# Attention scores on 32 rows of TensorE, the negated maximum added per head in PSUM, and one normalisation for two groups

## The chip, the cores and the metric

The kernel runs on all eight cores of one Trainium2 chip, each core with its own share of the batch and without any exchange between them. The metric is the device time in microseconds of the slowest core, as a median over runs.

## What is computed

One block of a gated cross-attention network, on x of 32 x 64 x 256. Each core takes 4 of the 32 batch entries.

```
# per batch entry; x: (64 channels, 256 positions); c: the context, same shape
xn = layernorm(x)                                  # over the 256 positions
q, k, v = Wq xn + bq, Wk c + bk, Wv c + bv         # 8 heads of 8 channels
q, k = rotary(q), rotary(k)
p = softmax(q k^T / sqrt(8))                       # per head, 256 x 256
x = x + tanh(g_xattn) * (Wo (p v) + bo)
xn = layernorm(x)
w = softmax over the two best of 8 experts (xn Wg)
x = x + tanh(g_ffn) * sum_e w_e * (silu(xn W1_e^T) * (xn W2_e^T)) W3_e^T     # 176 hidden units each
```

## The kernel before

Each core has 4 batch entries, laid out as two pairs (`PAIRS = 2`) of 2 x 64 channels on the 128 partitions, with 256 positions in the free dimension. The program is written by hand: every engine has its own list of instructions, whose order is the order of the source, and semaphores carry all dependences. There is no scheduler. Fp32 products that need accuracy are split into a rounded part and a rest (`hi`, `lo`), both fp32r.

**The attention.** A pair has 16 heads (2 entries x 8), taken in groups of `GH = 4`; a core has `GROUPS = 8` groups, so 32 heads. For a group n:

- `stack_k` and `stack_q` (TensorE) multiply a selection matrix `sel_r` with `kq_hi` and `kq_lo`, so that each of the 4 heads has a block of 32 rows: its 8 channels as rounded part, rest and a repetition, which makes one product out of the three that the split needs. The result is in `stk_bank`.
- ScalarE copies q to `qS` (`copy_q`) and k, once per head, to `kM` (`mask_k`): a tile of 128 rows in which only the 32 rows of that head are not zero (and rows of ones). All matrix products so run over 128 rows, and the mask separates the heads.
- `score(n, h)` gives scores with query positions on partitions in `s_bank`, two products of 256 columns; `row_max` (VectorE) takes the negated maximum of each row.
- After four heads, `split_max` (two VectorE operations) writes the four maxima as two bf16 parts into `mpl`, `add_max(n)` (TensorE) adds them to the stacked q in `stk_bank`, and `copy_qm` (ScalarE) copies the result to `qM`. With the rows of ones in `kM`, `score_t(n, h)` then gives transposed scores, with the maximum already subtracted, in `st_bank`.
- `expo` (ScalarE) takes the exponential into `probs`; `weigh(n, s)` (TensorE) multiplies with v and a column of ones, each head in its own 32 columns of the array, into `pv_bank`; `normalise` (VectorE, four steps) transposes, takes the reciprocal of the sum, multiplies and transposes back into `att`.

**The order.** TensorE runs a group's scores while it runs the transposed scores of the group before; its list per group is in the loop `for n in range(3, last)` of `build`. `project_out(p)` multiplies with Wo; `turn_x2(0)` and `up(0, ...)` begin the expert layer of pair 0 while the last group is still being weighed. From there to the end come the expert products (`up`, `turn_h`, `down`), with VectorE choosing the experts (`choose`, `route`) and forming the gated units (`glu_u`, `glu_v`). GpSimd splits the expert weights meanwhile.

The instructions of the attention on TensorE are L295 (`stack_k`), L304 (`stack_q`), L316 (`score`), L326 (`add_max`), L338 (`score_t`), L352 (`weigh`) and L361 (`project_out`). On ScalarE they are L587 (`copy_q`), L593 (`mask_k`), L604 (`copy_qm`), L610 (`expo`), L580 (`copy_v`); on VectorE L765 (`row_max`), L776 and L779 (`split_max`), L786 to L796 (`normalise`).

## Time and profile before

| | us |
|---|---|
| median of 3 runs (slowest core) | 93.02 (92.83 to 93.74) |
| span of the profiled execution, slowest core | 91.3 |
| spans of the eight cores in it | 88.1 to 91.3 |
| busy: TensorE / VectorE / ScalarE / GpSimd | 77.0 / 70.5 / 51.9 / 46.0 |
| attention, from the first stacking to the end of the split of x2 for pair 0 | 14.8 to 59.0 |

The span runs from the first to the last instruction of a core; the time of a run also holds what lies around it. Of the profiled execution only the span is given; the median of the runs is 1.7 us above it. All times within the profile are counted from the start of the span. Busy shares are averages over stages with different limits, so the working below looks at one group of the attention.

### The profile page before, as it was taken

How to read it: one execution, taken by the hardware profiler on the slowest of the kernel's cores; microseconds unless marked ns; L12 is line 12 of the kernel's file. 1: busy time of each engine (PE TensorE's matmuls, PEld its weight loads, DVE VectorE, ACT ScalarE, POOL GpSimd, SP SyncE). 2: the span in 40 equal slices, each digit the busy share in tenths (PEclk: the TensorE clock that was granted, in tenths of full speed). 3: DMA queues.
4: the chain of work that ended last, by engine and by line, in shares of the span. 5: the costliest groups of instructions: out<-in, count | busy, mean ns of one | idle time of the engine just before them, and what ended most of it. 6: DMA issues, size and time to landing. Idle time of an engine off the chain costs nothing.

```text
span 91.3 us, 1667 instructions; the slowest of 8 cores (88.1 to 91.3 us)
## 1 busy us (share of the span) xinstructions
PE 77.0 (84%) x548; PEld 60.0 (66%) x549; DVE 70.5 (77%) x170; ACT 51.9 (57%) x115; POOL 46.0 (50%) x53
## 2 busy tenths in 40 slices
PE   4941999677979496987989899999999999999970
PEld 1321887646947273755757455587888999999960
DVE  5329893498598989999998977899999778759420
ACT  6590692795799397896989956823203441034300
POOL 7537359389999999999910004991008400000000
PEclk9997557997599999999999999999999999999999
DMA  1698980000035545555510000000000000001001
GB/s 50 141 243 249 310 288 20 0 0 0 0 67 127 151 148 154 158 158 157 124 42 0 0 0 0 7 0 0 0 0 0 7 0 0 0 0 57 4 0 57
DMA packets 3463, 6.20 MB, mean 68 GB/s; under 512 B 512, under 2 KB 1664, under 8 KB 3456
## 3 DMA queue, kind: packets, MB, share of 16 engines
q1 hardware_dynamic: 3456, 6.11, 24.1%
q8 instruction: 4, 0.07, 0.3%
q14 instruction: 3, 0.02, 0.1%
HBM read 5.85 MB, written 0.26 MB: 67 GB/s over the span
## 4 chain that ended last, share of the span: by engine, by line
PE 45%; DVE 32%; issue 7%; ACT 6%; DMA 4%; POOL 1%; SPq 1%; ACTq 0%; DVEq 0%; POOLq 0%
DVE negm L765 7%; DVE mpl L776 6%; PE s_bank L316 5%; PE pv_bank L423 4%; PE aux L423 4%; PE s_bank L376 4%; PE stk_bank L376 4%; PE st_bank L338 4%; DVE mpl L779 4%; DMA xt<-in_x_dram 4%; PE pv_bank L352 4%; PE st_bank L264 3%; ACT kM L593 2%; ACT probs L610 2%; PE st_bank L413 2%
## 5 line engine op out<-in xcount | busy, mean ns | idle before, releaser
L765 DVE TENSOR_REDUCE negm<-s_bank 128x2 f32<-128x512 f32 x32 | 21.5, 682 | 5.0 <-PE s_bank L316 4.5
L610 ACT ACTIVATE probs<-st_bank 128x512 f32<-128x512 f32 x32 | 18.4, 594 | 3.7 <-PE st_bank L338 3.3
L316 PE MATMUL s_bank<-kM,qS 128*128 128x256 f32 x64 | 14.2, 308 | 1.8 <-DVE negm L765 0.8
L338 PE MATMUL st_bank<-qM,kM 128*128 128x256 f32 x64 | 14.8, 321 | 0.6 <-ACT probs L610 0.6
L338 PEld LDWEIGHTS st_bank<-qM,kM 128*128 128x128 f32 x64 | 10.2, 202 | 6.3 <-issue 3.8
L992 POOL TENSOR_TENSOR wup_lo<-w_raw,wup_hi 128x704 fp32r<-128x704 f32 (+1 forms) x8 | 13.7, 1711 | 0.7
L593 ACT ACTIVATE kM<-stk_bank 24x256 fp32r<-24x256 f32 x32 | 11.9, 372 | 2.5 <-PE stk_bank L295 1.9
L316 PEld LDWEIGHTS s_bank<-kM,qS 128*128 128x128 f32 x64 | 10.2, 199 | 3.2 <-ACT kM L593 2.4
L965 POOL TENSOR_SCALAR veps<-mv 128x1 f32<-128x1 f32 x4 | 1.0, 242 | 19.8 <-DVE mv L808 16.3
L352 PE MATMUL pv_bank<-probs,vE 128*32 128x256 f32 x128 | 10.0, 390 | 0.0
L635 ACT ACTIVATE hT_hi<-st_bank 128x512 fp32r<-128x512 f32 (+1 forms) x6 | 3.4, 563 | 7.5 <-PE st_bank L413 7.5
L999 POOL TENSOR_TENSOR wdn_lo<-w_raw,wdn_hi 128x704 fp32r<-128x704 f32 x4 | 6.9, 1718 | 0.3
L990 POOL TENSOR_SCALAR wup_hi<-w_raw 128x704 fp32r<-128x704 f32 (+1 forms) x8 | 6.3, 792 | 0.0
L264 PE MATMUL st_bank<-xn,wp 128*128 128x256 f32 x8 | 3.2, 522 | 3.3 <-DVE xn L728 3.3
L776 DVE CAST mpl<-negm 128x8 bf16<-128x8 f32 x8 | 5.9, 732 | 0.1
L326 PE MATMUL stk_bank<-ident_b,mpl 128*128 128x128 bf16 x16 | 2.3, 224 | 4.1 <-DVE mpl L779 4.1
L604 ACT ACTIVATE qM<-stk_bank 128x256 fp32r<-128x256 f32 x8 | 3.1, 383 | 3.5 <-PE stk_bank L326 3.4
L873 DVE TENSOR_TENSOR hT_lo<-st_bank,hT_hi 128x512 fp32r<-128x512 f32 (+1 forms) x6 | 3.8, 640 | 1.2 <-ACT hT_hi L635 1.2
L326 PEld LDWEIGHTS stk_bank<-ident_b,mpl 128*128 128x128 bf16 x16 | 0.9, 97 | 5.8 <-DVE mpl L779 5.3
L264 PEld LDWEIGHTS st_bank<-xn,wp 128*128 128x128 f32 x8 | 1.8, 256 | 3.9 <-issue 3.7
L566 ACT ACTIVATE sel_r<-cst 32x512 fp32r<-32x512 f32 x4 | 2.5, 627 | 3.3 <-DMA cst<-in_table_c_dram 3.2
L628 ACT ACTIVATE rot_a<-s_bank 128x352 f32<-128x352 f32 x4 | 1.8, 459 | 4.4 <-PE s_bank L376 4.4
(123 smaller groups left out, 194.0 us busy)
## 6 DMA issues: line engine op xcount, KB each, us to landing
w_raw<-in_w_up_dram SPq DMA_DIRECT2D x6, 352.0 KB, 3.5
w_raw<-in_w_down_dram SPq DMA_DIRECT2D x4, 352.0 KB, 3.1
w_raw<-in_w_up_dram SPq DMA_DIRECT2D x2, 356.0 KB, 6.8
cst<-in_table_c_dram SPq DMA_DIRECT2D x1, 324.0 KB, 5.9
tab<-in_table_a_dram SPq DMA_DIRECT2D x1, 258.5 KB, 4.7
ct<-in_ctx_dram SPq DMA_DIRECT2D x2, 128.0 KB, 3.7
xt<-in_x_dram SPq DMA_DIRECT2D x2, 128.0 KB, 4.3
out_dram<-res SPq DMA_DIRECT2D x2, 128.0 KB, 1.7
```

What stands on the lines that cost most here:

```text
L264: pe.matmul(to[:, r * T:(r + 1) * T], wp[:, 2 * i + r, :], src, start=True, stop=True).then_inc(done, 1)
L316: mm = pe.matmul(s_bank[h % 2][:, t * T:(t + 1) * T], qS[:, n % KBUF, t * P:(t + 1) * P], kM[:, n % KBUF, h, :], start=True, stop=True)
L338: mm = pe.matmul(st_bank[h % 2][:, s * T:(s + 1) * T], kM[:, n % KBUF, h, s * P:(s + 1) * P], qM[:, n % 2, :], start=True, stop=True)
L352: mm = pe.matmul(pv_bank[Q * j:Q * j + Q, 0:T], vE[:, p, s, g * GH + j, :], probs[:, n % 2, j, s, :], start=(s == 0), stop=(s == TC - 1))
L376: mm = pe.matmul(to, a[i](k), b[j](k), start=(first and n == 0 and k == 0), stop=(last and n == 2 and k == KD - 1))
L423: mm = pe.matmul(y_bank[p][:, 0:T], a[:, j % HBUF, i * P:(i + 1) * P], w[:, b0 + i, :], start=(b0 + i == 0 and m == 0), stop=(b0 + i == FC ...
L593: nc.scalar.activation(kM[rows, n % KBUF, j, :], k_stack(n)[rows], ACT.Identity).then_inc(k_masked, 1)
L610: nc.scalar.activation(probs[:, n % 2, h, :, :].rearrange("p s t -> p (s t)"), st_bank[h % 2][:], ACT.Exp, scale=SCALE).then_inc(exp_done, 1)
L765: nc.vector.tensor_reduce(negm[:, n % 2, h, :], s_bank[h % 2][:].rearrange("p (t s) -> p t s", t=TC), AX.X, ALU.max, negate=True).then_inc ...
L776: nc.vector.tensor_copy(hi, src).then_inc(m_split, 1)
L992: nc.gpsimd.tensor_tensor(up_piece(wup_lo, i), load_raw(i), up_piece(wup_hi, i).bitcast(F32), ALU.subtract).then_inc(up_split, 1)
L999: nc.gpsimd.tensor_tensor(dn_piece(wdn_lo, i), load_raw(UP_LOADS + i), dn_piece(wdn_hi, i).bitcast(F32), ALU.subtract).then_inc(dn_split, 1)
```

## The change

Heads are no longer separated by a mask. `copy_qk` copies all of `stk_bank` (q and k, 128x512) with one ScalarE instruction to `qkS`, and `score` and `score_t` use only the 32 partitions of their head, of both operands. `stack_k` and `stack_q` likewise use the 32 partitions of their group of `sel_r`, `kq_hi` and `kq_lo`. So the contraction of these products is 32 rows, at rows 0, 32, 64 or 96 of the array.

The maximum is no longer put into q. For each head, `score_t` leaves its sum open and `add_max(i)` adds two more products into the same bank: the column of negated maxima, repeated 128 times by a stride of zero, is the stationary operand, and the identity, repeated twice, is the moving one, 256 columns. There are three `st_bank`s instead of two, and one `stk_bank`. `split_max`, `mask_k`, `copy_qm`, the rows of ones and the tile `mpl` are gone.

For the output, `vE` gives two groups (`SLOTS = 2`) different columns of the same 32, with zeros elsewhere, so that `weigh` accumulates two groups in `pv_bank`, and `normalise` runs once for two groups. `project_out` has 2 products instead of 4.

The TensorE list becomes one loop over 32 heads. Cut to its core:

```diff
-            def score(n, h):
-                pe.wait_ge(k_masked, 4 * n + h + 1)
...
+            def score(i):
+                n, h = i // GH, i % GH
+                rows = slice(Q * h, Q * h + Q)
+                pe.wait_ge(qk_copied, n + 1)
+                if i >= 2:
+                    pe.wait_ge(reduced, i - 1)
                 for t in range(TC):
-                    mm = pe.matmul(s_bank[h % 2][:, t * T:(t + 1) * T], qS[:, n % KBUF, t * P:(t + 1) * P],
-                                   kM[:, n % KBUF, h, :], start=True, stop=True)
+                    mm = pe.matmul(s_bank[i % 2][:, t * T:(t + 1) * T], qkS[rows, n % KBUF, 0, t * P:(t + 1) * P],
+                                   qkS[rows, n % KBUF, 1, :], start=True, stop=True)
...
+            def score_t(i):
+                n, h = i // GH, i % GH
+                rows = slice(Q * h, Q * h + Q)
+                if i >= ST:
+                    pe.wait_ge(exp_done, i - ST + 1)
...
+                for s in range(TC):
+                    pe.matmul(st_bank[i % ST][:, s * T:(s + 1) * T], qkS[rows, n % KBUF, 1, s * P:(s + 1) * P],
+                              qkS[rows, n % KBUF, 0, :], start=(s == 0), stop=False, skip_group_check=True)
+
+            def add_max(i):
+                n, h = i // GH, i % GH
+                pe.wait_ge(reduced, i + 1)
...
+                both = st_bank[i % ST][:].rearrange("p (s t) -> p s t", s=TC)
                 for t in range(TC):
-                    mm = pe.matmul(stk_bank[n % 2][:, t * P:(t + 1) * P], mpl[:, n % 2, t, :], ident_b[:],
-                                   start=False, stop=True, skip_group_check=True)
...
+                    mm = pe.matmul(both[:, :, t * P:(t + 1) * P], negm[:, n % 2, h, t:t + 1].to_broadcast([P, P]),
+                                   ident_r[:, None, :].to_broadcast([P, TC, P]), start=False, stop=(t == TC - 1),
+                                   skip_group_check=True)
                 mm.then_inc(scored_t, 1)
...
-            for n in range(3, last):
-                score(n, 1)
-                weigh(n - 3, 1)
-                score_t(n - 1, 0)
...
+            for i in range(HEADS_ALL):
+                n, head = i // GH, i % GH
+                add_max(i)
+                if i + 2 < HEADS_ALL:
+                    score(i + 2)
+                    score_t(i + 2)
+                if head == 3 and n + 2 < GROUPS:
+                    stack_k(n + 2)
+                    stack_q(n + 2)
+                if n >= 1 and head in (1, 2):
+                    weigh(n - 1, head - 1)
+                if i == 4 * (GPP + 2):
+                    project_out(0)
             turn_x2(0)
-            score_t(last, 2)
-            weigh(last - 1, 1)
-            score_t(last, 3)
             up(0, 0, 1)
             up(0, 0, 0)
...
+            def copy_qk(n):
+                act.wait_ge(stacked, n + 1)
...
+                nc.scalar.activation(qkS[:, n % KBUF].rearrange("p k t -> p (k t)"), stk_bank[:], ACT.Identity).then_inc(qk_copied, 1)
...
+            for i in range(HEADS_ALL):
+                expo(i)
+                if i % GH == 3 and i // GH + 2 < GROUPS:
+                    copy_qk(i // GH + 2)
             copy_x2(0)
-            expo(last, 2)
-            expo(last, 3)
...
+            for i in range(HEADS_ALL):
+                row_max(i)
+                at, r = i % (SLOTS * GH), i // (SLOTS * GH) - 1
+                if r >= 0 and at == 4:
+                    normalise(r, 0)
...
```

TensorE's list in the middle of the attention, before: from the last transposed score of one group over the addition of the maximum to the stacking. A name with a number is a buffer; 128x256 is the output, and L352's 32x256 is one head's columns of the array.

```order
L338 MATMUL st_bank1<-qM,kM 128x256 x2
L326 MATMUL stk_bank1<-ident_b,mpl 128x128 x2
L316 MATMUL s_bank1<-kM,qS 128x256 x2
L352 MATMUL pv_bank<-probs,vE 32x256 x4
L338 MATMUL st_bank0<-qM,kM 128x256 x2
L316 MATMUL s_bank0<-kM,qS 128x256 x2
L295 MATMUL stk_bank1<-kq_hi,sel_r 128x256
L295 MATMUL stk_bank1<-kq_lo,sel_r 128x256
L304 MATMUL stk_bank1<-kq_hi,sel_r 128x256
L304 MATMUL stk_bank1<-kq_lo,sel_r 128x256
```

The same place in the changed kernel, heads 1 to 3 of a group, where L334 is `add_max` (128 rows of the array), L310 `score`, L323 `score_t`, L289 and L298 the stacking (32 rows each), and L350 `weigh`.

```order
L334 MATMUL st_bank0<-ident_r,negm 128x2x128 x2
L310 MATMUL s_bank1<-qkS 128x256 x2
L323 MATMUL st_bank2<-qkS 128x256 x2
L350 MATMUL pv_bank<-probs,vE 32x256 x4
L334 MATMUL st_bank1<-ident_r,negm 128x2x128 x2
L310 MATMUL s_bank0<-qkS 128x256 x2
L323 MATMUL st_bank0<-qkS 128x256 x2
L350 MATMUL pv_bank<-probs,vE 32x256 x4
L334 MATMUL st_bank2<-ident_r,negm 128x2x128 x2
L310 MATMUL s_bank1<-qkS 128x256 x2
L323 MATMUL st_bank1<-qkS 128x256 x2
L289 MATMUL stk_bank<-kq_hi,sel_r 128x256
```

An addition of the maximum, which stood once in a group, now stands ahead of every head's scores, and it is between products on 32 rows each time.

TensorE's list at the passage to the expert layer, before: `turn_x2(0)` is L368, `up(0, 0, 1)` begins with the L376 rows.

```order
L338 MATMUL st_bank0<-qM,kM 128x256 x2
L338 MATMUL st_bank1<-qM,kM 128x256 x2
L352 MATMUL pv_bank<-probs,vE 32x256 x4
L368 MATMUL aux<-cst,xn 128x128 x2
L338 MATMUL st_bank0<-qM,kM 128x256 x2
L352 MATMUL pv_bank<-probs,vE 32x256 x4
L338 MATMUL st_bank1<-qM,kM 128x256 x2
L376 MATMUL s_bank1<-wup_hi,xT_hi 128x360 x2
```

The same in the changed kernel, with L364 as `turn_x2(0)` and L372 as `up`.

```order
L350 MATMUL pv_bank<-probs,vE 32x256 x4
L334 MATMUL st_bank1<-ident_r,negm 128x2x128 x2
L364 MATMUL aux<-cst,xn 128x128 x2
L372 MATMUL s_bank1<-wup_hi,xT_hi 128x360 x2
```

The transposition of x2 now comes behind the whole loop, and nothing of the attention is left between it and the first expert product.

## Rows read from the trace of the kernel before

**Rows 1.** The cores: span and mean granted TensorE clock (1 is full speed).

```profile
core 0: 88.6 us, clock 0.995
core 2: 91.3 us, clock 0.944
```

**Rows 2.** Stretches of core 2: busy of PE, PEld, DVE, ACT, POOL, then clock, DMA.

```profile
20.00:25.00 5.00, 4.29 (x20) 3.85 (x21) 3.67 (x7) 3.38 (x10) 4.75 (x7) 0.66 0.00 0
36.55:41.66 5.11, 4.24 (x39) 2.94 (x39) 5.04 (x11) 4.19 (x10) 4.94 (x5) 1.00 0.52 141
```

**Rows 3.** The chain of waits over one group of the attention: start, length, what.

```profile
36.55 0.28 PE stk_bank L326 x2
...
37.12 0.57 PE pv_bank L352 x8
37.69 0.43 PE st_bank L338 x2
38.12 0.25 PE s_bank L316 x2
...
39.91 0.90 DVE mpl L776
...
40.93 0.69 DVE mpl L779
...
41.66 0.29 PE stk_bank L326 x2
```

**Rows 4.** Groups by line: shapes, count, busy us, mean ns of one, idle before.

```profile
L765 DVE TENSOR_REDUCE negm<-s_bank 128x2 f32<-128x512 f32 x32 | 21.5, 682 | 5.0 <-PE s_bank L316 4.5
L610 ACT ACTIVATE probs<-st_bank 128x512 f32<-128x512 f32 x32 | 18.4, 594 | 3.7 <-PE st_bank L338 3.3
L593 ACT ACTIVATE kM<-stk_bank 24x256 fp32r<-24x256 f32 x32 | 11.9, 372 | 2.5 <-PE stk_bank L295 1.9
L604 ACT ACTIVATE qM<-stk_bank 128x256 fp32r<-128x256 f32 x8 | 3.1, 383 | 3.5 <-PE stk_bank L326 3.4
```

**Rows 5.** TensorE in order of time, a piece of the group of rows 3.

```profile
37.05 0.64 PE L352 MATMUL pv_bank<-probs,vE 128*32 128x256 f32 x8
37.62 0.50 PE L338 MATMUL st_bank<-qM,kM 128*128 128x256 f32 x2
...
38.20 0.28 PE L295 MATMUL stk_bank<-kq_hi,sel_r 128*128 128x256 f32 x1
38.31 0.28 PE L295 MATMUL stk_bank<-kq_lo,sel_r 128*128 128x256 f32 x1
```

**Rows 6.** The weight loads (PEld) in the same piece of time.

```profile
36.72 0.19 PEld L316 LDWEIGHTS s_bank<-kM,qS 128*128 128x128 f32 x1
37.05 0.16 PEld L352 LDWEIGHTS pv_bank<-probs,vE 128*32 128x32 f32 x8
37.62 0.30 PEld L338 LDWEIGHTS st_bank<-qM,kM 128*128 128x128 f32 x2 [0.41 <-ACT qM L604]
```

**Rows 7.** The chain of waits at the start of the attention and at its end.

```profile
14.34 0.52 PE s_bank L443 x8
14.86 0.45 PE stk_bank L295 x2
...
17.42 0.43 PE st_bank L264 x2
...
53.40 1.01 PE aux L361 x8
...
57.79 0.38 PE aux L368 x2
58.20 0.39 ACT xT_hi L615
58.61 0.42 DVE xT_lo L818
```

**Rows 8.** ScalarE in order of time: the copies of v.

```profile
20.46 0.66 ACT L580 ACTIVATE vE<-pv_bank 128x256 f32<-128x256 f32 x2
```

More of the change, by code:

```diff
@@ L35 @@
 GROUPS = PAIRS * GPP
+SLOTS = 2
+REGIONS = GROUPS // SLOTS
 Q = P // GH
@@ L447, in _ @@
             stack_q(0)
-            project_q(1, st_bank[0], 0)
-            score(0, 0)
+            for r in range(2):
+                project_q(1, st_bank[2], r)
             pe.wait_ge(gates_ready, 1)
-            score(0, 1)
-            project_q(1, st_bank[0], 1)
+            score(0)
+            score_t(0)
+            score(1)
+            score_t(1)
             stack_k(1)
             stack_q(1)
-            pe.wait_ge(rope_copied, 2)
-            score(0, 2)
-            score(0, 3)
@@ L506, in _ @@
-            score(last, 1)
-            weigh(last - 3, 1)
-            score_t(last - 1, 0)
-            score(last, 2)
-            score_t(last - 1, 1)
-            score(last, 3)
-            project_out(0)
-            score_t(last - 1, 2)
-            weigh(last - 2, 0)
-            add_max(last)
-            score_t(last - 1, 3)
-            weigh(last - 2, 1)
-            score_t(last, 0)
-            score_t(last, 1)
-            weigh(last - 1, 0)
+            for i in range(HEADS_ALL):
[11 more added lines that the diff above has]
+                    project_out(0)
@@ L638, in _ @@
             nc.scalar.activation(table_loaded[:], powers[:], ACT.Exp)
[L640 to L648 removed]
+            copy_sel()
             act.wait_ge(small_in, 32)
@@ L880, in _ @@
             nc.vector.memset(zeros_b[:], 0.0).then_inc(zeros_ready, 1)
-            for i in range(KBUF - 1):
-                nc.vector.memset(kM[:, i].bitcast(F32), 0.0).then_inc(k_zeroed, 1)
             norm_stats(0)
```

345 lines of the change are left out of this document (105 added, 240 removed).

## The prediction

> **What bounds the kernel now.** I read the view of the cores first [rows 1]: core 2, the slowest, has 91.3 us and a mean granted clock of 0.944, while core 0 with 0.995 has 88.6. The clock at the start of a core thus decides which core is slowest; from 20 to 25 us core 2 was granted 0.66 of full speed [rows 2], a mix of the two levels of 1.2 and 2.4 GHz. I then read the chain of waits. The attention lies between the first stacking at 14.9 and the end of the x2 split at 59.0 [rows 7]; behind it come about 30 us of routing and expert products that the change leaves alone but for small things. So the question is what one group of the attention costs. In its middle the chain repeats every 5.11 us, from one `add_max` at 36.55 to the next at 41.66 [rows 3]. In this stretch VectorE is busy 5.04 of 5.11 us, TensorE 4.24, ScalarE 4.19 [rows 2], at full clock. VectorE is the bound: four row maxima of 0.68 [rows 4], the two steps of `split_max`, 0.90 and 0.69 here, and the steps of a normalisation in between [rows 3]. TensorE stands waiting for `split_max` once in each group.
>
> **VectorE and ScalarE, relieved.** Per group, VectorE loses 0.90 + 0.69 = 1.59 us. Row maxima and `split_max` take 4 x 0.68 + 1.59 = 4.3 of its 5.04, so a normalisation is about 0.7; it now runs once for two groups, a little wider, so 0.4 per group. What stays is 2.73 + 0.4 = 3.1 us. ScalarE loses four copies of 0.37 and one of 0.38 for `qM` [rows 4], and the copy for `qS`; one copy of 128x512 takes their place, 0.6 by the exponential of the same shape. What stays is 4 x 0.594 + 0.6 = 3.0 us. If either of them were still the bound, a group would take 3.1 us and the attention would shrink by 2 us a group. Neither will be, because of the third engine.
>
> **TensorE, product by product.** Products of 256 columns that follow each other start 0.12 us apart [rows 5], and a pair of them adds 0.25 to the chain [rows 3]. `weigh` adds 0.57, and the pair behind `weigh` adds 0.43 instead of 0.25 [rows 3]. The new count for a group:
> - 8 products of `score`, 8 of `score_t`, 4 of stacking, as before, and 8 of `add_max` with 256 columns, where there were 2 with 128. 28 x 0.12 = 3.36 us. I take a product over 32 rows at the price of one over 128: it streams the same 256 columns. The stationary operand with stride zero and the identity with a repeated dimension have no row here; I take them at the same 0.12, with ends at 0.12 and at 0.24 (twice as slow, 0.96 a group more).
> - 2 x 0.57 for `weigh`, and 2 x 0.18 for the pair behind it: 1.50 us. The zeros in `vE` change no shape.
>
> That makes 4.86 us, already more than both other engines have.
>
> **The change of the array's shape.** Rows 5 and 6 show why the pair behind `weigh` is dearer. `weigh` uses the array as 128 rows by 32 columns, everything else uses 128 by 128. Within one shape the weights of the next product are loaded while the previous one runs, since the products start 0.12 apart though each load takes 0.19. At the change of shape this cover is gone: the loads for `weigh` start only at 37.05, 0.33 us after the load before them, and 0.07 before the last product of `score` ends (37.12 in rows 3); the load behind `weigh`, at 37.62, again starts 0.07 before the end of its last product, and then 0.41 us have passed without a load [rows 6]. That one is put down to ScalarE's `qM`, but I see the same 0.07 on both sides, and so read it as a wait for the array to be empty. Its price, where a full 128-column load follows, is 0.43 - 0.25 = 0.18 us.
>
> The changed list alternates shapes far more often. `add_max` uses all 128 rows, `score`, `score_t` and the stackings use 32. This is two changes per head, 8 a group; at the two heads that have a `weigh` one of them is the passage out of `weigh` already counted, so 6 are new. I have no row of a product on 32 rows. The nearest rows are those two sides of `weigh`: 0.18, and I take 0.19 with the issue around it. The ends are 0 (a change in rows alone costs nothing) and 0.29 (half as much again). Less than zero is possible only for products on different rows that overlap as the heads of `weigh` do; within a head all four products sit on the same rows, so only the 4 stackings could, for at most 0.1 a group. With 6 x 0.19 = 1.14 a group takes **6.0 us**, against 5.11.
>
> A page states the rule for this. The Trainium skill, TensorEngine Tiling (Array Packing), Key Properties, says that changing the tiling mode, unlike changing the tile, requires the engine to drain; with `weigh` the trace agrees (the 0.07 on both sides). By this rule the sum is 6.0 a group, without it 4.86.
>
> **The whole attention on core 2.**
> - Start. The product with bv halves, -0.25 of 0.52 [rows 7], so the first stacking is at 14.6. 4 stackings 0.48; change of shape 0.19; the two q projections of pair 1, 0.43 each [rows 7]; change 0.19; scores of heads 0 and 1, 8 x 0.12; 4 stackings 0.48; change 0.19. The first `add_max` stands at 18.0. The memsets, the rows of ones and three of four selection copies that go were beside the loads at the start and give nothing.
> - Group 0, without `weigh`: 3.36 + 8 x 0.19 = 4.9. The exponentials start late here, since ScalarE has stacking copy 1 (0.6) and the copies of v (2 x 0.33 = 0.66 before, four instructions now, about 1.2 [rows 8]) ahead of them; `score_t(3)` waits for `expo(0)`. I take 0.6: 5.5.
> - Groups 1 to 5: 30.0.
> - Group 6 has no stacking, -0.5, and `project_out(0)`, which was 1.01 [rows 7] and is now half of it plus a change of shape: 6.2.
> - Group 7: two heads with scores, two without, 4.0.
>
> Sum 45.7, which ends at 63.7. Then a cover is lost: the last exponential (0.6), `copy_x2` 0.39 and the split 0.42 [rows 7] stand in a row with nothing on TensorE, since ScalarE's list now has `copy_x2(0)` behind all exponentials. With the handovers the split ends at 65.5, where it was 59.0: +6.5. Behind it, VectorE has one normalisation less before the routing; the first expert product has to be waited for anyway, so I take off 0.2 (ends 0 and 0.7). GpSimd's weight splits end long before they are needed. Result: +6.3 us on the profiled span of 91.3; the runs' median is 1.7 above the span, and I add to that: 93.0 + 6.3 = **99.3 us**.
>
> **Rivals.**
> - *The change between 128 and 32 rows is free.* Then about 47 changes of 0.19, 9 us, fall out, TensorE with 4.86 a group still bounds, and the time is 90.3: faster. It decides below 0.06 a change, where 90.3 + 47 x 0.06 is the time of the kernel before. For it speaks only that no row shows such a change; against it the two sides of `weigh`. Chance 0.13, and it spreads from 88 to 94.
> - *Loads on 32 rows are not covered.* If a product on 32 rows lets no load for the same rows run beside it, each of 20 products per group shows at least 0.11 of its load: 2.2 us a group, 16 in all, 115 us. `weigh` speaks against it: its second round of loads runs under the first round of products (all eight loads in 0.16 us [rows 6]). Chance 0.05.
> - *The clock falls.* Core 2 was granted 0.66 over 5 us when TensorE's work was broken up by waits [rows 2]. In the middle stretch, with 0.87 us of idle time a group, it kept 1.00, and the new list is broken up more often but never for so long. One such spell adds about 2 us and stays in the range; a lasting one would double the products' 3.36 a group, +25 us. Chance of the latter 0.03.
> - *VectorE stays the bound*, because each head's maximum is now waited for singly: `add_max(i)` waits for `row_max(i)`, with scores, transposed scores and `weigh` queued behind it. But `score(i)` runs two heads ahead; from its end, 0.7 for the maximum must fit into a head of 1.1 to 1.7 us. It fits, and costs something only if the first rival holds. It gives the same 90.3 to 92.
>
> The Trainium skill, TensorE: Matmul & The Clock Gate, "Why this matters for your kernels", says that a single product with a contraction of 32 takes as long as one with 128 and that the gain lies in tiles running side by side. No row here shows such a product; by it, 0.12 is the right price and the fewer rows bring nothing.
>
> **How the numbers follow.** Forecast 99.3, chance 0.79, with a range of its own from 94.5 (half the price of a change) to 104 (half as much again, or one spell of low clock and some slower `add_max`). Outside it lie the free change and the two dear cases. The range of 94 to 104 leaves out about 0.2. A measurement of this kernel can tell about 1% from no change. Slower by over 1%: 0.79 + 0.05 + 0.03, less a little at the low end, 0.86. Within 1%: 0.03, from the upper edge of the first rival. Faster: 0.11.
>
> **What would show it.** In the changed profile: a group of about 6.0 us; `row_max` waiting for `score` in most heads, ScalarE for `add_max`; TensorE with loads that start only 0.07 before the end of the product ahead, at each `add_max` and each `score` behind one; pairs within a shape 0.24 apart. If products after a change of rows start 0.12 apart, the step of the shape is wrong. If `add_max` products are over 0.2 apart, the operands with stride zero cost. If the x2 split ends near 65 but the end moves by more than 6.5, the tail was misread.

## The result, and the profile after

The changed kernel takes **126.22 us** (median of 4 runs, 125.97 to 126.55), the kernel before on the same chip 93.38 (92.83 to 93.81). The ratio is 1.351, with a 95% interval from 1.343 to 1.360. The forecast was 99.3 with a range of 94 to 104. So the sign was right and the size was not: 26.9 us came on top. Medians and extremes here are over all executions, while a ratio is formed only from those in which no die lagged behind the other at a lower clock, so it can differ by about a per cent from the quotient of two medians.

The cores come first again. All eight are slow (120.7 to 124.5 us), and all with a mean granted clock near 0.7, where [rows 1] had 0.944 and 0.995.

```profile
core 0: 123.0 us, clock 0.681
...
core 2: 124.5 us, clock 0.669
```

The page of the changed kernel shows when. The rows are the busy tenths of TensorE and its granted clock in 40 slices of 3.1 us, then the shares of the chain of waits by engine.

```profile
PE   6609999999999999999999999999889999999990
...
PEclk9975699555555555555555555555555999999999
...
PE 88%; DVE 3%; DMA 3%; ACT 1%; POOL 1%; SPq 1%; issue 1%; POOLq 0%
```

TensorE has become the bound, as forecast: 88% of the chain is its work. But for 24 slices in a row it had half the clock, and for nearly all of that time it was busy. On every core the clock stood at full speed from about 12 to 15 us until 18 to 22 us, fell to 0.50 there, and came back only at 88 to 97 us, when the attention was over. The stretches of core 2 give it in numbers (columns as in [rows 2]):

```profile
15.00:20.00 5.00, 4.93 (x32) 3.80 (x32) 2.34 (x6) 3.55 (x10) 4.50 (x8) 1.00 0.00 2
...
41.90:52.30 10.40, 10.40 (x47) 6.99 (x45) 4.01 (x8) 2.99 (x5) 2.46 (x3) 0.50 0.14 35
52.30:61.80 9.50, 9.50 (x46) 6.08 (x45) 2.86 (x5) 2.99 (x5) 0.00 (x0) 0.50 0.01 3
```

The second and third rows are one group of the attention each. TensorE is busy 100% of both, VectorE 2.9 to 4.0 us, ScalarE 3.0. A group takes 9.5 to 10.4 us, against 5.11 in [rows 3]. The first group went from the `add_max` at 17.9 to that at 22.8, 4.9 us, and on this core the clock fell within it, at 21.6.

The chain over a head or two in the middle of the attention answers to [rows 3]. L334 is `add_max`, L310 `score`, L323 `score_t`, L289 and L298 the stacking.

```profile
51.06 0.43 PE st_bank L323 x2
51.48 0.43 PE stk_bank L289 x2
51.91 0.43 PE stk_bank L298 x2
52.34 0.72 PE st_bank L334 x2
53.06 0.72 PE s_bank L310 x2
```

The same chain before the fall, at 2.4 GHz:

```profile
18.41 0.43 PE s_bank L310 x2
18.84 0.24 PE st_bank L323 x2
19.08 0.43 PE st_bank L334 x2
```

At 1.2 GHz a pair of products within a shape takes 0.43, and a pair behind a change of rows 0.72, so the change costs 0.29. At 2.4 GHz the pairs take 0.24 and 0.43, and the change costs 0.19. Nothing but TensorE stands in these pieces. The weight loads beside it answer to [rows 6]:

```profile
51.72 0.33 PEld L298 LDWEIGHTS stk_bank<-kq_lo,sel_r 32*128 32x128 f32 x1
52.26 0.50 PEld L334 LDWEIGHTS st_bank<-ident_r,negm 128*128 128x128 f32 x2 [0.22 <-issue]
52.99 0.50 PEld L310 LDWEIGHTS s_bank<-qkS 32*128 32x128 f32 x2 [0.22 <-ACT qkS L529]
```

The load behind each change starts 0.07 to 0.08 before the last product of the other shape ends in the chain (52.26 against 52.34, 52.99 against 53.06). That is what [rows 6] showed around `weigh`. "issue" and ScalarE's `qkS` as releasers mean nothing here, since both had long been done.

Two groups by line, answering to [rows 4]: both engines need about their time of before for one instruction, and now stand idle for 40.1 and 43.9 us ahead of them.

```profile
L653 DVE TENSOR_REDUCE negm<-s_bank 128x2 fp32r<-128x512 f32 x32 | 22.1, 692 | 40.1 <-PE s_bank L310 40.1
L536 ACT ACTIVATE probs<-st_bank 128x512 f32<-128x512 f32 x32 | 19.1, 599 | 43.9 <-PE st_bank L334 43.2
```

Last, the passage to the expert layer in order of time, answering to the end of [rows 7]:

```profile
89.73 0.38 ACT L541 ACTIVATE xT_hi<-aux 128x256 fp32r<-128x256 f32 x1
90.14 0.42 DVE L694 TENSOR_TENSOR xT_lo<-aux,xT_hi 128x256 fp32r<-128x256 f32 x1 [2.72 <-ACT xT_hi L541]
...
90.62 0.67 PE L372 MATMUL s_bank<-wup_hi,xT_hi 128*128 128x360 f32 x1 [0.99 <-DVE xT_lo L694]
```

The split of x2 ends at 90.56 (forecast 65.5), and TensorE waits 0.99 us for it, the lost cover. From there to the end it is 33.9 us, against 32.3 before and 32.1 forecast. So 25.1 of the missing 26.9 us lie in the attention, and 1.8 behind it, where the clock stayed low until 96.7.

### The profile page after: what moved, and what is told of

Same layout as the page of the kernel before. It is cut to its first block, busy times and chain, and to the rows that moved or that the text cites. A ratio compares the mean times of both kernels' runs of the same rounds, so it can differ in the third digit from the quotient of the medians.

```text
span 124.5 us, 1614 instructions; the slowest of 8 cores (120.7 to 124.5 us)
## 1 busy us (share of the span) xinstructions
PE 115.3 (93%) x583; PEld 83.0 (67%) x583; DVE 58.5 (47%) x135; ACT 36.4 (29%) x70; POOL 43.2 (35%) x53
## 4 chain that ended last, share of the span: by engine, by line
PE 88%; DVE 3%; DMA 3%; ACT 1%; POOL 1%; SPq 1%; issue 1%; POOLq 0%
PE st_bank L334 18%; PE s_bank L310 17%; PE pv_bank L350 13%; PE st_bank L323 10%; PE s_bank L372 8%; PE stk_bank L372 3%; PE aux L420 3%; PE pv_bank L420 3%; PE st_bank L372 3%; DMA xt<-in_x_dram 3%; PE st_bank L259 2%; PE st_bank L410 2%; DVE xn L613 2%; PE aux L259 1%; PE pv_bank L272 1%; PE aux L358 1%
## 5 line engine op out<-in xcount | busy, mean ns | idle before, releaser
L653 DVE TENSOR_REDUCE negm<-s_bank 128x2 fp32r<-128x512 f32 x32 | 22.1, 692 | 40.1 <-PE s_bank L310 40.1
L536 ACT ACTIVATE probs<-st_bank 128x512 f32<-128x512 f32 x32 | 19.1, 599 | 43.9 <-PE st_bank L334 43.2
L334 PEld LDWEIGHTS st_bank<-ident_r,negm 128*128 128x128 f32 x64 | 15.2, 296 | 15.7 <-DVE negm L653 11.6
L334 PE MATMUL st_bank<-ident_r,negm 128*128 128x256 f32 x64 | 24.3, 478 | 0.1
L310 PE MATMUL s_bank<-qkS 32*128 32x256 f32 x64 | 23.4, 468 | 0.0
L310 PEld LDWEIGHTS s_bank<-qkS 32*128 32x128 f32 x64 | 14.6, 288 | 6.7 <-issue 4.8
L323 PE MATMUL st_bank<-qkS 32*128 32x256 f32 x64 | 18.4, 389 | 0.0
L350 PE MATMUL pv_bank<-probs,vE 128*32 128x256 f32 x128 | 17.1, 635 | 0.0
L323 PEld LDWEIGHTS st_bank<-qkS 32*128 32x128 f32 x64 | 15.8, 303 | 0.0
L529 ACT ACTIVATE qkS<-stk_bank 128x512 fp32r<-128x512 f32 x8 | 4.8, 597 | 6.5 <-PE stk_bank L298 6.5
L350 PEld LDWEIGHTS pv_bank<-probs,vE 128*32 128x32 f32 x128 | 3.4, 143 | 4.0 <-issue 4.0
L372 PE MATMUL s_bank<-wup_hi,xT_hi 128*128 128x352 f32 (+1 forms) x16 | 4.9, 389 | 1.0 <-DVE xT_lo L694 1.0
L372 PE MATMUL s_bank<-wup_hi,xT_lo 128*128 128x352 f32 (+1 forms) x16 | 4.5, 367 | 0.0
L372 PE MATMUL s_bank<-wup_lo,xT_hi 128*128 128x352 f32 (+1 forms) x16 | 4.5, 367 | 0.0
```

The lines of the kernel that those rows point to most:

```text
L310: mm = pe.matmul(s_bank[i % 2][:, t * T:(t + 1) * T], qkS[rows, n % KBUF, 0, t * P:(t + 1) * P], qkS[rows, n % KBUF, 1, :], start=True, st ...
L323: pe.matmul(st_bank[i % ST][:, s * T:(s + 1) * T], qkS[rows, n % KBUF, 1, s * P:(s + 1) * P], qkS[rows, n % KBUF, 0, :], start=(s == 0), s ...
L334: mm = pe.matmul(both[:, :, t * P:(t + 1) * P], negm[:, n % 2, h, t:t + 1].to_broadcast([P, P]), ident_r[:, None, :].to_broadcast([P, TC, ...
L350: mm = pe.matmul(pv_bank[Q * j:Q * j + Q, 0:T], vE[:, p, s, g * GH + j, :], probs[:, n % 2, j, s, :], start=first, stop=last_one)
L372: mm = pe.matmul(to, a[i](k), b[j](k), start=(first and n == 0 and k == 0), stop=(last and n == 2 and k == KD - 1))
L536: nc.scalar.activation(probs[:, n % 2, h, :, :].rearrange("p s t -> p (s t)"), st_bank[i % ST][:], ACT.Exp, scale=SCALE).then_inc(exp_done, 1)
```

## The experiments

The open question was why the clock fell. There were three theories. *Breaks*: the array is emptied 8 times a group. *Rows*: most products use 32 of the array's 128 rows. *History*, which came up on the way: what happens at one moment, around 20 us, decides for good. "Before" below is the kernel before, measured on the same chip beside the experiments: median 94.44 us for e1 to e4, 94.06 for e5 to e8, 93.50 for e9 to e12 and 93.69 for e13 and e14. A core's execution either kept the full clock or lost it, and some kernels had cores of both kinds; the time is that of the slowest core. Where a kernel uses more than a head's 32 rows without the mask (e1, e2, e4, e9, e11, e14), the scores of several heads are summed; the instructions are otherwise the same.

### e1: all products on 128 rows

```diff
-                rows = slice(Q * h, Q * h + Q)      # also in stack_k, stack_q (g for h), score_t
+                rows = slice(0, P)
```

> The changed kernel with score, score_t and both stackings over all 128 rows instead of 32, everything else the same (so heads are summed and the attention is not the reference's). No product but weigh and the output projection then has another array shape than the rest. In the changed kernel TensorE was granted about 0.50 of its clock from 23 to 93 us, and a product behind a change of shape came about 0.3 us later than one within a shape. Both theories, that the clock is low because of the few rows, and that it is low because of the breaks at the changes of shape, expect the same here: granted clock near 1.00 in the attention, products 0.12 apart, a group near 4.9 us, time 89 to 93 us. If the clock stays near 0.5, something else in the new list holds it (the repeated stationary operand, the order).

Measured: 92.47 us (91.04 to 92.60), before 94.44 (91.99 to 95.06). The stretch of core 4 through most of the attention (TensorE first, the clock third from the end):

```profile
20.00:55.00 35.00, 34.92 (x302) 26.12 (x301) 23.34 (x43) 19.36 (x35) 25.82 (x26) 1.00 0.34 84
```

The clock holds, with TensorE busy 34.92 of 35 us and 5.1 us a group. Nothing but the rows differs from the changed kernel, so the rows, by one way or the other, are the cause of some 34 us. The pair of `add_max` adds 0.24 here, so its operands with stride zero cost nothing. This kernel also has no change of rows, so breaks and rows are not yet apart.

### e2: 64 rows instead of 32

```diff
-                rows = slice(Q * h, Q * h + Q)      # also in stack_k, stack_q, score_t
+                rows = slice(64 * (h // 2), 64 * (h // 2) + 64)
```

> The changed kernel with score, score_t and the stackings over 64 rows (two heads summed, not the reference's attention). The number of changes of array shape is that of the changed kernel. Theory breaks: clock near 0.5 in the attention, time near 126 us. Theory rows: the clock is higher than in the changed kernel; at full clock the breaks alone remain, with a group near 6.0 us and a time near 99 us; at a mean clock between the two, between 99 and 126 us.

Measured: 127.91 us (127.44 to 128.68). The cores of the profiled execution:

```profile
core 3: 94.1 us, clock 0.959
core 4: 124.9 us, clock 0.672
core 5: 93.4 us, clock 1.000
```

One program, and cores of two kinds: over the 4 runs, 16 of the 32 executions of a core kept the clock. Core 5 runs the changed kernel's list, on 64 rows, at full speed, the case the forecast had worked out. Its chain of waits:

```profile
43.22 0.57 PE pv_bank L350 x8
43.79 0.43 PE st_bank L334 x2
...
45.77 0.23 PE st_bank L323 x2
46.00 0.43 PE st_bank L334 x2
46.43 0.43 PE s_bank L310 x2
```

`weigh` 0.57, a pair behind a change 0.43, a pair within a shape 0.23: a change of rows costs 0.20 at 2.4 GHz, in both directions. A group takes 6.0 us, or 5.5 in the three groups where the stacking runs beside a `score` on other rows. Such products start together:

```profile
44.15 0.38 PE L310 MATMUL s_bank<-qkS 64*128 64x256 f32 x1
44.17 0.39 PE L289 MATMUL stk_bank<-kq_hi,sel_r 64*128 64x256 f32 x1
```

### e3: the maximum on 32 rows too

```diff
-  mm = pe.matmul(both[...], negm[:, n % 2, h, t:t + 1].to_broadcast([P, P]), ident_r[:, None, :]...
+  mm = pe.matmul(both[...], negm[Q * h:Q * h + Q, n % 2, h, t:t + 1].to_broadcast([Q, P]), ident_r[Q * h:Q * h + Q, None, :]...
```

> The changed kernel with add_max over the 32 rows of its head too: only 32 of the 128 positions of a half get their maximum subtracted, which leaves the softmax as it is but for its rounding. All products of the loop but weigh are then on 32 rows, and 6 of 10 changes of shape in a group are gone. Theory rows: the clock stays near 0.50; products 0.21 apart; what goes is 6 breaks of 0.3 us a group, about 14 us in all, time near 112 us. Theory breaks: the clock is near 1.00, a group near 4.9 us, time 89 to 93 us.

Measured: 104.48 us (103.95 to 104.90), all cores between 0.708 and 0.747. Core 3 in the attention, then two products of core 2 in order of time:

```profile
25.00:60.00 35.00, 33.92 (x233) 20.36 (x232) 16.82 (x30) 14.33 (x26) 18.43 (x15) 0.50 0.32 83
```

```profile
40.12 0.58 PE L334 MATMUL st_bank<-ident_r,negm 32*128 32x256 f32 x1
40.12 0.58 PE L310 MATMUL s_bank<-qkS 32*128 32x256 f32 x1
```

The changes between 128 and 32 rows are gone, only those around `weigh` are left, and the clock still falls on every core. So breaks are not needed for the fall. It is 22 us faster than the changed kernel at the same low clock, more than I expected, because `add_max` of one head and `score` of another now sit on different rows and run at the same time: 6.4 to 7.2 us a group.

### e4: 128 rows, and a break at each head

```diff
+                pe.matmul(s_bank[i % 2][:, 0:16], qkS[0:Q, n % KBUF, 0, 0:P], qkS[0:Q, n % KBUF, 1, 0:16],
+                          start=True, stop=True)      # ahead of each score of e1
```

> The kernel with 128 rows throughout, and ahead of each head's scores one product of 16 columns on 32 rows into the same bank, whose result the scores overwrite (heads summed, not the reference's attention). Two changes of shape per head as in the changed kernel, but nearly all columns run over 128 rows. Theory rows: clock near 1.00, each change costs about 0.19 us, group 6.0 to 6.3 us, time 99 to 102 us: this would be the forecast's own case. Theory breaks: clock near 0.5, time 125 to 130 us.

Measured: 101.33 us (101.15 to 101.55), clock between 0.966 and 1.000. Core 7 in the attention, then the chain of core 0 (L309 is the added product, L312 `score`, L336 `add_max`):

```profile
20.00:60.00 40.00, 40.00 (x295) 29.44 (x293) 20.98 (x35) 18.66 (x35) 24.12 (x22) 1.00 0.28 74
```

```profile
42.25 0.23 PE st_bank L336 x2
42.48 0.20 PE s_bank L309
42.68 0.43 PE s_bank L312 x2
```

As many breaks as in the changed kernel, and the clock holds on every core; a group takes 6.4 us. The break into 32 rows costs 0.20 with its short product and the one out of it 0.20 again. So breaks alone do not bring the clock down in a list that is otherwise dense, and their price stands confirmed a second time.

### e5: the kernel before, with only its scores on 32 rows

```diff
-  qS[:, n % KBUF, t * P:(t + 1) * P], kM[:, n % KBUF, h, :]
+  qS[Q * h:Q * h + Q, n % KBUF, t * P:(t + 1) * P], kM[Q * h:Q * h + Q, n % KBUF, h, :]      # score alone
```

> One part alone: the kernel before with score on the 32 rows of its head (the masked keys are zero elsewhere, so the result is the same), everything else as before. 8 of 28 products of a group (weigh aside) are then on 32 rows, with two changes of shape around each pair, up to 8 a group. Theory of the forecast (breaks only): TensorE goes from 4.24 busy of 5.11 us by 8 x 0.19 = 1.5 us to 5.8 a group, time 97 to 99 us at full clock. Theory rows: the same unless a quarter of the products is enough to take the clock away; with a clock of 0.5 TensorE alone needs 9 us a group, time over 115 us. The rows theory as I have it from the 64-row kernel, which ran at either level on different cores, does not say which; between is possible, with some cores at each.

Measured: 120.47 us (120.06 to 121.39), ratio 1.299 (1.290 to 1.309). Core 3:

```profile
30.00:70.00 40.00, 40.00 (x164) 24.21 (x165) 19.80 (x39) 19.71 (x44) 17.09 (x15) 0.50 0.25 65
```

The masked rows of zeros, which add nothing to the result, were worth 26 us (120.47 against 94.06). A group has 22 products beside `weigh`, not 28 as the expectation says; with eight of them on 32 rows, all eight cores fall to half the clock, at 19 to 23 us, with 9.2 us a group. The new design is not needed for it at all.

### e6: the changed kernel with a dense product of zeros per head

```diff
+                pe.matmul(s_bank[i % 2][:], zeros_b[:, 0:P], zeros_b[:], start=True, stop=True)      # bf16, 512 columns
```

> The changed kernel with one more bf16 product of 512 columns over 128 rows of zeros ahead of each head's scores, into the same bank, which the scores overwrite. Work is added and no break. If low activity by few rows holds the clock down, the clock comes back near 1.00 and the kernel gets faster than the changed one in spite of more work: group 6.0 + 4 x 0.21 = 6.9 us, time 103 to 108 us. If products on 32 rows hold the clock down whatever else runs, the clock stays at 0.5 and 32 x 0.43 = 14 us come on top: 138 to 141 us.

Measured: 141.34 us (141.23 to 141.38), ratio 1.523 (1.514 to 1.532). In the profiled execution cores 0 and 4 took 100.8 and 100.6 us at clock 1.000, the other six 136.8 to 139.5 at 0.655 to 0.679; over the 4 runs 6 of 32 kept the clock. The filler moves some cores to the other kind, but not safely, and the slowest of eight decides.

### e7: the kernel before, with the shared normalisation alone

```diff
-                blocks = oT[:, n % 2, :]...           # normalise(n), once a group
+                blocks = oT[:, r % 2, :]...           # normalise(r), once for two groups, vE with two slots
```

> One part alone: the kernel before with two groups sharing one region of pv_bank, one normalisation and half the output projection, everything else as before. VectorE bounds a group with 5.04 of 5.11 us busy; half a normalisation of about 0.7 us goes, 0.35 a group, and some more at the passage to the expert layer. Expected: 2 to 3 us less than the kernel before, on the same chip 0.97 to 0.98 of it. Rival: TensorE or ScalarE becomes late and takes it back: within 1%.

Measured: 93.00 us (92.54 to 93.64) against 94.06; ratio 1.003 (0.997 to 1.010), no difference. A group still takes 5.1 us, though VectorE has less to do. Core 2 in order of time shows where the gain went, VectorE's `split_max` (L776, L779) beside GpSimd's splitting of the expert weights:

```profile
36.29 1.71 POOL L992 TENSOR_TENSOR wup_lo<-w_raw,wup_hi 128x704 fp32r<-128x704 f32 x1
...
37.09 0.94 DVE L776 CAST mpl<-negm 128x8 bf16<-128x8 f32 x1
...
37.95 0.90 POOL L990 TENSOR_SCALAR wup_hi<-w_raw 128x704 fp32r<-128x704 f32 x1
...
38.14 0.76 DVE L779 TENSOR_TENSOR mpl<-negm,mpl 128x8 bf16<-128x8 f32 x1
```

The cast of eight elements a row ends at 38.03, with GpSimd's instruction (38.00); the next step at 38.90, again with GpSimd's (38.85). In the kernel before, in a stretch without GpSimd, the same two steps are short:

```profile
54.16 0.18 DVE L776 CAST mpl<-negm 128x8 bf16<-128x8 f32 x1
...
54.41 0.19 DVE L779 TENSOR_TENSOR mpl<-negm,mpl 128x8 bf16<-128x8 f32 x1
```

So part of what [rows 2] counts as busy VectorE is waiting for GpSimd, and it fills what a shorter normalisation frees. No run took GpSimd's work away, but the trace of the kernel before bears it out twice. On its eight cores, the 34 steps of `split_max` with no GpSimd instruction beside them took 0.18 to 0.19 us. The 94 with one took 0.75 in the median and up to 1.69, and 74 of them end within 0.06 us of the end of a GpSimd instruction. And core 2 has one whole group with GpSimd silent (columns as in [rows 2]):

```profile
46.22:50.30 4.08, 4.08 (x38) 2.94 (x38) 3.69 (x11) 3.71 (x11) 0.00 (x0) 1.00 0.00 1
```

That group takes 4.08 us, not 5.11, and TensorE is busy for all of it. The transfers are silent in it too, so that it is GpSimd and not they rests on the steps and their ends. And 4.08 is less than the 4.86 that the new list needs without any change of shape. The Trainium skill, SBUF — State Buffer, "SBUF: two separate sides", says that the port pair which VectorE and GpSimd share is locked for a whole instruction by the one that starts first, and that the other fully blocks; on VectorE's side this holds for steps with two SBUF inputs or in a two-port mode. L779, with the inputs `negm` and `mpl`, agrees, ending 0.05 behind GpSimd's instruction; the cast ends 0.03 behind, and no view shows its mode.

### e8: the new design with the mask kept

128 rows throughout with `kM` and its mask, `add_max` per head, shared normalisation, and `turn_x2(0)` ahead of the last head.

```diff
-  qkS[rows, n % KBUF, 0, t * P:(t + 1) * P], qkS[rows, n % KBUF, 1, :]
+  qS[:, n % KBUF, t * P:(t + 1) * P], kM[:, n % KBUF, h, :]
...
-            turn_x2(0)
+                if i == HEADS_ALL - 2:
+                    turn_x2(0)
```

> The changed design with the mask kept: keys in a masked tile again, copied per head by ScalarE between the exponentials, all products of the loop over 128 rows, the maximum still added per head in PSUM, one normalisation for two groups; and x2 turned one head earlier, so that its copy does not stand behind the last exponential. The result is the reference's. The kernel with 128 rows and summed heads had 92.5 against 94.4 of the kernel before on its chip. The masked copies put ScalarE at 4.25 us a group, under TensorE's 4.9, and the earlier turning should give 1 us more: expected 0.96 to 0.975 of the kernel before. Rival: ScalarE delays the exponentials and TensorE waits for banks, then 0.98 to 1.00.

Measured: 94.40 us (92.97 to 94.87) against 94.06; ratio 1.007 (0.996 to 1.017), no difference. Core 0:

```profile
35.00:40.00 5.00, 4.99 (x44) 3.79 (x44) 3.52 (x7) 3.95 (x9) 4.83 (x5) 1.00 0.56 150
```

The clock holds, and a group takes 5.12 us. VectorE has 3.5 of 5 us instead of nearly all, but TensorE has 4.99: eight `add_max` products of 256 columns have taken what VectorE and ScalarE gave back. That is the design without its trouble with the clock, and it is no gain.

### e9: the first two groups on 128 rows, the rest on 32

```diff
-                rows = slice(Q * h, Q * h + Q)
+                rows = slice(0, P) if n < 2 else slice(Q * h, Q * h + Q)
```

> The changed kernel with the first two groups (8 heads) over 128 rows and the other six on 32 rows as in the changed kernel (the first two groups sum their heads). Seen so far: every core of the changed kernel was granted the high level until about 21 to 23 us, fell there and stayed at 1.2 GHz to the end of the attention; with 64 rows, and with filler products, some cores did not fall at that place and then kept 2.4 GHz throughout, breaks and all. Theory history: what decides is whether the clock falls at the thin start of the attention, since products on few rows do not bring it back but also do not make it fall; with 128 rows there, the clock stays near 1.00 to the end and the time is 96 to 100 us. Theory level: products on 32 rows cannot hold the high level; the clock falls some microseconds after the third group begins, time 112 to 120 us.

Measured: 115.54 us (114.46 and 116.63; before 93.50). Core 0, before and after its fall:

```profile
28.00:38.00 10.00, 9.79 (x81) 6.47 (x80) 7.00 (x12) 4.67 (x8) 9.67 (x9) 1.00 0.59 142
41.00:70.00 29.00, 29.00 (x131) 18.30 (x124) 11.52 (x23) 8.36 (x14) 7.00 (x8) 0.50 0.08 24
```

All eight cores pass the start at full clock and fall later, at 35 to 42 us, once products on 32 rows make up the list. So it is not something about the start; *history* falls.

### e10: e5 with its first two groups on 128 rows

```diff
+                    rows = slice(0, P) if n < 2 else slice(Q * h, Q * h + Q)      # score alone
```

> The kernel before with score on the 32 rows of its head from the third group on, over 128 rows in the first two (the result stays the reference's). With score on 32 rows from the start the time was 120.5 at a clock of 0.71 mean. Theory history: on cores that do not fall in the first two groups the clock stays near 1.00, time 95 to 100 us. Theory level: it falls once the third group begins, time 112 to 118 us.

Measured: 116.70 us (116.59 and 116.81), ratio 1.253 (1.232 to 1.274). Six cores fell at 26 to 28 us and took 113.5 to 115.0 us; core 6 (90.6 us, clock 0.980) did not, and core 0 (94.5 us, 0.943) was low only from 22.2 to 25.6 us, within the groups on 128 rows. In the other run one core of eight kept the clock (90.7 us, 0.979). With scores alone on 32 rows in the kernel before, either level can hold.

### e11: groups 3 and 4 on 128 rows, the rest on 32

```diff
-                rows = slice(Q * h, Q * h + Q)
+                rows = slice(0, P) if n in (3, 4) else slice(Q * h, Q * h + Q)
```

> The changed kernel with groups 3 and 4 of 0 to 7 over 128 rows (heads summed there), the other six on 32 rows. The clock falls at about 22 us as in the changed kernel. If dense products over 128 rows bring the level back, it rises to 1.00 within these two groups. Theory history: it then stays there through groups 5 to 7 on 32 rows; time near 112 us. Theory level: it falls again some microseconds after group 5 begins; time 116 to 122 us. If it does not rise in groups 3 and 4, what brings it back is the absence of changes of shape, since those stay.

Measured: 115.17 us (114.13 to 116.12). Core 0, then core 3, in the same stretches:

```profile
25.00:38.00 13.00, 13.00 (x58) 8.44 (x58) 3.46 (x5) 3.48 (x6) 12.59 (x11) 0.50 0.56 142
42.00:52.00 10.00, 9.99 (x87) 6.92 (x85) 6.24 (x11) 5.37 (x10) 2.15 (x2) 1.00 0.15 39
57.00:66.00 9.00, 9.00 (x71) 5.95 (x70) 6.55 (x14) 4.56 (x8) 2.10 (x4) 1.00 0.01 2
```

```profile
57.00:66.00 9.00, 9.00 (x46) 5.37 (x44) 3.25 (x5) 2.55 (x5) 0.00 (x0) 0.50 0.01 2
```

With the products on 128 rows the clock comes back on all eight cores, at 40 to 43 us. Then the list is on 32 rows again: core 0 keeps 1.00 to the end and issues 71 products in 9 us (cores 0, 2, 6 and 7 end at 99.9 to 100.9 us), core 3 falls and issues 46. Cores 4 and 5 fall with it, at 54 us, and core 1 for a moment at 67. Same list, same busy share of 100%, two levels.

### e12: fillers in the first heads only

```diff
+                if 2 <= i < 10:
+                    for _ in range(2):
+                        pe.matmul(s_bank[i % 2][:], zeros_b[:, 0:P], zeros_b[:], start=True, stop=True)
```

> The changed kernel with two bf16 products of 512 columns over 128 rows of zeros ahead of the scores of heads 2 to 9 only, overwritten by the scores; the result is unchanged. They add 16 x 0.21 = 3.4 us at full clock. Theory history: the clock is held over the start and stays up: about 99 + 3 = 102 us where no core falls. Theory level: the clock falls some microseconds behind head 9, at about 35 us, time 115 to 122 us.

Measured: 121.70 us (120.92 and 122.48), ratio 1.307 (1.278 to 1.336). The cores keep the full clock to 35 to 46 us and then fall, as in e9 by another means.

### e13: the kernel before, with a break at each head

```diff
+                pe.matmul(s_bank[h % 2][:, 0:16], qS[0:Q, n % KBUF, 0:P], kM[0:Q, n % KBUF, h, 0:16],
+                          start=True, stop=True)      # ahead of each score
```

> The kernel before with one product of 16 columns on 32 rows ahead of each head's scores, overwritten by them (the result is unchanged): two changes of shape per head, all other products over 128 rows, the waits of the kernel before kept. If few rows are what loses the clock: near 1.00, and a time of 96 to 101 us from the breaks (8 x 0.2 us a group, against 0.9 us of idle time). If breaks and waits together lose it: clock near 0.5, over 115 us.

Measured: 115.24 us (111.19 to 125.21, 5 runs). The spread goes with how many cores fell: in each run one to five had a mean clock below 0.90. In the profiled execution it is one:

```profile
core 6: 109.4 us, clock 0.844
core 7: 97.3 us, clock 1.000
```

The cores that keep the clock have 95.8 to 97.7 us, where those of the kernel before had 88.1 to 91.3: the breaks themselves cost some 7 us, and one core that falls another 12. In e4 the same breaks left the clock alone, in a list without the other waits of the kernel before.

### e14: 128 rows, only the scores on 32

```diff
-                rows = slice(Q * h, Q * h + Q)      # in stack_k, stack_q and score_t; score keeps its 32 rows
+                rows = slice(0, P)
```

> The changed kernel with score alone on 32 rows, score_t and the stackings over 128 rows (heads summed, not the reference's attention): 8 of 28 products of a group on 32 rows, two changes of shape per head as in the kernel with filler breaks, which kept 1.00 and had 101.3 us. If a quarter of the products on 32 rows is enough: clock near 0.5 on most cores, 120 to 128 us. If the waits of the kernel before were needed as well: clock near 1.00, 98 to 101 us.

Measured: 101.35 us (101.27 to 101.52), ratio 1.095 (1.084 to 1.105), clock 0.966 to 1.000. Core 7:

```profile
30.00:60.00 30.00, 30.00 (x208) 19.60 (x206) 16.07 (x28) 13.21 (x23) 14.49 (x12) 1.00 0.29 74
```

A quarter of the products on 32 rows, with the breaks of the changed kernel, and all cores keep the clock. The same eight products a group lost it in e5, in the list of the kernel before.

### What they settle

| list | products on 32 rows | breaks | granted clock in the attention |
|---|---|---|---|
| kernel before | none | around `weigh` | 1.00, but low on two cores from about 21.5 to 25 us |
| e1, e8 | none | around `weigh` | 1.00, all cores |
| e4 | one short one a head | each head | 1.00, all cores |
| e14 | scores | each head | 1.00, all cores |
| e13, waits of before | one short one a head | each head | either, 1 to 5 of 8 cores fall in a run |
| e5, waits of before | scores | each head | 0.50, all cores |
| e3 | all but `weigh` | around `weigh` | 0.50, all cores |
| changed kernel | all but `weigh`, `add_max` | each head | 0.50, all cores |

In the changed kernel the 32 rows cause the loss: e1 differs from it in nothing else, e4 and e14, which have its breaks but most products on 128 rows, keep the clock, and e3, without those breaks, loses it. What the added rows hold does not explain it: in e1 they hold other heads' values, in e8 zeros, and both keep it. Breaks alone don't do it in a dense list (e4), nor do the waits of the kernel before alone. But few rows are not the only way to lose the clock: breaks in the list with those waits (e13) lose it on some cores, and with the scores on 32 rows there (e5) on all. What stays open is what exactly decides for a core whose list can hold either level: e2, e6, e10, e11 and e13 had cores of both kinds under one program. No version beat the kernel before by more than the measurement is uncertain.

## Why the prediction was wrong

**VectorE and ScalarE, relieved: right.** A group costs ScalarE 2.99 us (forecast 3.0) and VectorE 2.86 or 4.01, without and with a normalisation, 3.4 in the mean (forecast 3.1; a normalisation costs 0.6 a group, not 0.4). Neither is the bound.

**TensorE, product by product: right at the clock it was made for.** 28 products and two `weigh` were to take 4.86 us; e1, with no change of rows, takes 5.1, so the sum lacks 0.2. The product on 32 rows costs what one on 128 does (pairs of 0.24 in the changed kernel at 18.84 and of 0.23 in e4), and those with operands of stride zero 0.12 each, by their pair in e1. The Trainium skill, TensorE: Matmul & The Clock Gate, "Why this matters for your kernels", has that a single product on 32 rows takes as long as one on 128 and that the gain lies in products side by side; these pairs agree with the first, and the two products of e3 that start together at 40.12 with the second.

**The change of the array's shape: right in mechanism and price.** 0.19 was forecast; 0.19 was measured in the changed kernel before its clock fell, 0.20 in e2 and e4 at 2.4 GHz, and 0.29 at 1.2 GHz in the changed kernel. The sign was the load that starts 0.07 to 0.08 before the array is empty. The Trainium skill, TensorEngine Tiling (Array Packing), Key Properties, says that a change of mode needs a drain; the trace agrees. One small term was too small: I gave the overlap of stackings with other rows 0.1 us a group, and e2 shows 0.5 in the groups where it happens.

**The whole attention: right in its order, 4 us too dear at full clock.** The first `add_max` came at 17.9 (forecast 18.0). Group 0 took 4.9 us against 5.5, with its last part already at the low clock; the 0.6 for late exponentials did not come. Core 5 of e2 shows the rest: its span is 93.4 us, where the forecast's was 97.6. Of the 4.2 us, 0.7 is its earlier first `add_max` (17.3), 0.9 is group 0 (4.6), 1.4 the overlap of stackings in groups 1 to 5, 0.5 the passage to the split and 0.8 the part behind it; groups 6 and 7 took 0.1 more than forecast, together. With the 1.7 us between span and run that makes 95.1 us, an estimate for this list at full clock on such a core, at the low end of the range. The lost cover came, with 0.99 us of waiting.

**The rivals.** "The clock falls" was the one that happened, and it had a chance of 0.03. **This is the step that failed.** Its price of +25 us lies near the measured +26.9, but partly by luck. It doubled only the products' 3.36 us a group; `weigh` grew too, from 0.57 to 1.01, and a change from 0.19 to 0.29, so that a group takes 9.5 to 10.4 us instead of 5.5 to 6.0. Against core 5 of e2 the fall costs 31 us (124.5 against 93.4), and the terms that were 4 us too dear hid the difference. The reason for its small chance was wrong outright: "it kept 1.00, and the new list is broken up more often but never for so long". I looked at the length of the idle pieces, since core 2's low stretch in [rows 2] was broken up by waits. The changed kernel has no idle pieces at all, 10.40 busy of 10.40 us, and has 0.50. What differs, by e1 and e3, is how many of the array's rows the products use, which I had priced in time alone: "it streams the same 256 columns". The trace of before held no product on 32 rows, and so nothing about the clock under a list of them; that was a reason to keep a case open, not to close it. "Free change" is excluded by the 0.19 and 0.20. "Loads on 32 rows not covered" is excluded: in the changed kernel loads of 0.33 us run beside products 0.21 apart. It would have given 115 us, and anyone who read only the total would have taken that for the nearest case.

**VectorE as the bound before: only in part.** The forecast read 5.04 busy of 5.11 us as work. e7 took half a normalisation out and nothing moved, and `split_max` is stretched beside GpSimd; with GpSimd silent, TensorE bounds the old list at 4.08 us a group. So the change relieves an engine that bounds a group only while GpSimd works, and makes the other one longer. The free-change rival said 90.3 us; e1, which is nearly that case, has 92.47, with 5.1 us of TensorE a group instead of 4.86.

The Trainium skill, TensorE: Matmul & The Clock Gate, "What's actually happening", says that the idle state is the slow one and that activity releases the engine. Read with the profile's busy share, that would give the changed kernel the full clock; it measured 0.50 with TensorE busy 10.40 of 10.40 us, so the measurement decides against that reading.

## What to carry to other kernels

Before a change that puts TensorE's products on fewer rows, keep a case in which the granted clock halves, priced on all of TensorE's time in it and not only on the products' streaming (here a group of 5.5 to 6.0 us became one of 9.5 to 10.4), and give it a real chance when no trace shows such a list at full clock: rows of zeros can be worth more than the work they seem to waste. Look at the granted clock of each core first, since the busy share looks the same at both levels. Where products on fewer rows are wanted, let their neighbours sit on other rows (they then run side by side, e3), and don't alternate with products on all 128, at 0.2 to 0.3 us a change.

## What was not expected of the hardware

- The granted clock stayed at 0.50 for 68 to 75 us on all eight cores, with TensorE busy nearly all of that time, and one program ran on some cores at 1.00 and on others at 0.50 (93.4 and 125 us in e2).
- Products on 128 rows brought the clock back within a stretch of two groups in e11; after it, the same list on 32 rows held either level.
- Products on different rows start 0.00 to 0.02 us apart.
- A step of VectorE on eight elements a row took 0.94 us beside GpSimd and 0.18 without it.
